# An eight-core transformer block: c loaded first, scaled chunks written back to PSUM, another pass order, exponentials 1,024 wide

### What is the reference?

```python
# x: 2,048 x 512, 32 heads of 64, of which the last 2 are global (causal over all keys)
mod = silu(c) @ wmod                      # sa, ca, ga, sb, cb, gb
h = layernorm(x) * (1 + ca) + sa
q, k, v = h @ Wq.T, h @ Wk.T, h @ Wv.T    # rope on q and k
out_local  = sliding_window_attention(q[:30], k[:30], v[:30])   # blocks of 256, 128 keys back
out_global = softmax(causal(q[30:] @ k[30:].T / 8)) @ v[30:]
x = x + ga * (concat(out_local, out_global) @ Wo.T + bo)
h = layernorm(x) * (1 + cb) + sb
x = x + gb * (sparsify_2to4(silu(h @ w_gate) * (h @ w_up)) @ w_down)
```

### What was edited?

ScalarE and VectorE share the making of hT0 in another way: ScalarE writes the scaled chunk back into its PSUM bank (turned_full), and VectorE subtracts the high part from that, behind all scales and behind the preparation of mod_cols. The load of c moves ahead of those of x_first, and the wait ahead of the loads of w_mod is dropped. Own heads take the low-by-high pass last for all four chunks. The exponentials of the global heads go from sixteen of up to 512 columns to eight of up to 1,024; those of the first query tile stand ahead of and at unit V 0 1, which itself stands one step later; the split of Q1 on ScalarE stands at KT 3.

```diff
@@ -177,15 +177,15 @@
 BEFORE = [("H", 0), ("H", 1), ("G", 0, 0), ("U",), ("Q", 0, 0), ("Q", 0, 1), ("K", 0, 0), ("K", 0, 1), ("QT",), ("KT", 0), ("K", 0, 2),
           ("G", 1, 0), ("G", 1, 1), ("G", 2, 0), ("KT", 1), ("G", 2, 1), ("G", 3, 0), ("KT", 2), ("G", 3, 1)]
 
-G_LEAD = [("S", 0, 3), ("S", 0, 0), ("V", 0, 0), ("KT", 3), ("S", 0, 1), ("S", 0, 2), ("V", 0, 1), ("S", 1, 3), ("S", 1, 0), ("S", 1, 1),
+G_LEAD = [("S", 0, 3), ("S", 0, 0), ("V", 0, 0), ("KT", 3), ("S", 0, 1), ("S", 0, 2), ("S", 1, 3), ("V", 0, 1), ("S", 1, 0), ("S", 1, 1),
           ("S", 1, 2), ("V", 0, 2)]
 G_STEPS = [u for u in G_LEAD if u[0] == "S"]
 G_ROWS = 4
 
 G_TURNS = 16
 
-G_EXPS_IN_LEAD = {("V", 0, 1): [(hd, 0, ch) for hd in range(2) for ch in range(4)], ("S", 1, 2): [(0, 1, 0), (0, 1, 1)]}
-G_EXP_AFTER = {0: (0, 1, 2), 1: (0, 1, 3), 2: (1, 1, 0), 4: (1, 1, 1), 6: (1, 1, 2), 8: (1, 1, 3)}
+G_EXPS_IN_LEAD = {("S", 0, 2): [(0, 0, 0), (0, 0, 1)], ("V", 0, 1): [(1, 0, 0), (1, 0, 1)], ("S", 1, 2): [(0, 1, 0)]}
+G_EXP_AFTER = {0: (0, 1, 1), 2: (1, 1, 0), 6: (1, 1, 1)}
 G_EXPS = [e for u in G_LEAD for e in G_EXPS_IN_LEAD.get(u, [])] + list(G_EXP_AFTER.values())
 G_SIDE = {9: [("TK", 0)], 11: [("TQ", 0)], 14: [("AG",)]}
 
@@ -326,7 +326,7 @@
         moments = sb("moments", [P, GT, 2, 3], F32R, hold)
         g_least = sb("g_least", [P, OWN, 2, 4], F32, hold)
         g_neg = sb("g_neg", [P, OWN, 2], F32, hold)
-        g_den = sb("g_den", [P, OWN, 2, 4], F32, hold)
+        g_den = sb("g_den", [P, OWN, 2, 2], F32, hold)
         g_total = sb("g_total", [P, G_ROWS], F32, hold)
         g_inverse = sb("g_inverse", [P, G_ROWS], F32, hold)
         ag = sb("ag", [P, OWN * P], F32, hold)
@@ -410,7 +410,7 @@
         wc_high, wc_low, joint_step, rows_ready = sem("wc_high"), sem("wc_low"), sem("joint_step"), sem("rows_ready")
         mod_first_loaded, cols_ready = [sem(f"mod_first_loaded{i}") for i in range(HC)], sem("cols_ready")
         low_rows_step = sem("low_rows_step")
-        t_done, t_high, t_shift, t_read = sem("t_done"), sem("t_high"), sem("t_shift"), sem("t_read")
+        t_done, t_high, t_full, t_read = sem("t_done"), sem("t_high"), sem("t_full"), sem("t_read")
         moments_step, moments_turned, moments_copied, table_scaled = sem("moments_step"), sem("moments_turned"), sem("moments_copied"), sem("table_scaled")
         ident_ready, silu_ready, eps_ready = sem("ident_ready"), sem("silu_ready"), sem("eps_ready")
         gate_step, gate_ready, scale_ready = sem("gate_step"), sem("gate_ready"), sem("scale_ready")
@@ -447,7 +447,6 @@
         def moments_bank(k):
             return (ps_s + ps_p)[k - 1]
 
-        less_shift = turn[:, :, :, :].rearrange("p r i n -> p (r i) n")
 
         g_rows = turn[:, 0, 0, 0:OWN * P]
 
@@ -505,10 +504,10 @@
                 def load_x_turned(k):
                     sp.dma_start(raw_rows(k), x_turned[k - 1, :, :, :]).then_inc(x_raw_loaded[k], 16)
 
+                sp.dma_start(silu_c[:, :], c_rep).then_inc(c_loaded, 16)
                 for i in range(GT):
                     sp.dma_start(xg_tile(0, i), x_groups[0, :, i, :]).then_inc(x_first_loaded[i], 16)
-                sp.dma_start(silu_c[:, :], c_rep).then_inc(c_loaded, 16)
-                sp.wait_ge(x_first_loaded[0], 16)
+
                 def load_mod(c):
                     sp.dma_start(w_mod[:, c, :, :], wmod_first[c, :, :, :]).then_inc(mod_first_loaded[c], 16)
 
@@ -661,6 +660,11 @@
                     act.wait_ge(t_done, c + 1)
                     act.wait_ge(scale_ready, c + 1)
                     nc.scalar.activation(hT0_hi[:, c, :], t_bank(c)[:, :], ACT.Identity, bias=modc[:, c:c + 1], scale=modc[:, HC + c:HC + c + 1]).then_inc(t_high, 1)
+
+                def turned_full(c):
+
+                    act.wait_ge(t_high, c + 1)
+                    nc.scalar.activation(t_bank(c)[:, :], t_bank(c)[:, :], ACT.Identity, bias=modc[:, c:c + 1], scale=modc[:, HC + c:HC + c + 1]).then_inc(t_full, 1)
 
                 def joint_high():
 
@@ -740,8 +744,12 @@
                 turned_high(0)
                 turned_high(1)
                 w.high(act, "G")
+                turned_full(0)
+                turned_full(1)
                 turned_high(2)
                 turned_high(3)
+                turned_full(2)
+                turned_full(3)
                 w.high(act, "Q0")
                 joint_high()
                 side(("H", 0))
@@ -773,12 +781,12 @@
                 side(("G", 3, 1))
                 w.high(act, "K1", (side_done, last_use("K1")))
 
-                def g_exponent(hd, qt, ch):
+                def g_exponent(hd, qt, half):
 
                     act.wait_ge(g_min, qt + 1)
-                    part = prob_g[hd][qt][:, 4 * P * ch:4 * P * ch + g_width(qt, ch)]
+                    part = prob_g[hd][qt][:, 8 * P * half:8 * P * half + 4 * P + g_width(qt, 2 * half + 1)]
                     nc.scalar.activation(part, part, ACT.Exp, bias=g_neg[:, qt, hd:hd + 1], scale=-1.0,
-                                         accum_out=g_den[:, qt, hd, ch:ch + 1]).then_inc(g_exp, 1)
+                                         accum_out=g_den[:, qt, hd, half:half + 1]).then_inc(g_exp, 1)
 
                 def g_weights_high(n):
                     width = len(g_blocks(n)) * P
@@ -790,7 +798,7 @@
                 for u in G_LEAD:
                     if u[0] != "S":
                         side(u)
-                    if u == ("V", 0, 1):
+                    if u == ("KT", 3):
                         w.high(act, "Q1", (side_done, last_use("Q1")))
                     for e in G_EXPS_IN_LEAD.get(u, []):
                         g_exponent(*e)
@@ -964,8 +972,8 @@
                         if u in BANK_HELD_BY:
                             pe.wait_ge(side_read, NUMBER[BANK_HELD_BY[u]] + 1)
                     rows, weights, n = (hT0_hi, hT0_lo), w.parts("G"), 0
-                    for a, b, half in [(a, b, half) for half in range(2) for a, b in ((0, 0), (0, 1), (1, 0))]:
-                        for c in (2 * half, 2 * half + 1):
+                    for a, b, cs in ((0, 0, (0, 1)), (0, 1, (0, 1)), (0, 0, (2, 3)), (0, 1, (2, 3)), (1, 0, range(HC))):
+                        for c in cs:
                             if (a, b) == (0, 0):
                                 pe.wait_ge(t_high, c + 1)
                                 w.wait_high(pe, "G", c)
@@ -1075,7 +1083,7 @@
 
                 def g_turn(n):
                     hd = n // 8
-                    pe.wait_ge(g_exp, G_EXPS.index((hd, 1, n % 8 // 2)) + 1)
+                    pe.wait_ge(g_exp, G_EXPS.index((hd, 1, n % 8 // 4)) + 1)
                     if n >= 4:
                         pe.wait_ge(g_pt_lo, n - 3)
                     for b, (t, qt) in enumerate(g_blocks(n)):
@@ -1259,15 +1267,10 @@
                         dve.wait_ge(moments_step, 2 * k - 1)
                         nc.vector.tensor_tensor(moments[:, :, :, 2], mv[:, group, :], f32(moments[:, :, :, 0]), ALU.subtract).then_inc(moments_step, 1)
 
-                def turned_shift(c):
-
-                    dve.wait_ge(t_high, c + 1)
-                    nc.vector.tensor_scalar(less_shift[:, c, :], f32(hT0_hi[:, c, :]), modc[:, c:c + 1], None, ALU.subtract).then_inc(t_shift, 1)
-
                 def turned_low(c):
 
-                    dve.wait_ge(t_shift, c + 1)
-                    nc.vector.scalar_tensor_tensor(hT0_lo[:, c, :], t_bank(c)[:, :], modc[:, HC + c:HC + c + 1], less_shift[:, c, :], ALU.mult, ALU.subtract).then_inc(t_read, 1)
+                    dve.wait_ge(t_full, c + 1)
+                    nc.vector.tensor_tensor(hT0_lo[:, c, :], t_bank(c)[:, :], f32(hT0_hi[:, c, :]), ALU.subtract).then_inc(t_read, 1)
 
                 def joint_lows():
 
@@ -1411,21 +1414,15 @@
                 dve.wait_ge(silu_ready, 1)
                 first_modulation(0)
                 first_modulation(1)
-                turned_shift(0)
-                turned_shift(1)
                 w.low_on_vector(dve, "G")
-                turned_low(0)
-                turned_low(1)
                 first_modulation(2)
                 first_modulation(3)
                 dve.wait_ge(scale_ready, HC)
-                turned_shift(2)
-                turned_low(2)
-                turned_shift(3)
-                turned_low(3)
                 shifts, scales = [modc[:, i * HC:(i + 1) * HC].rearrange("p (c a) -> p c a", a=1).broadcast_to([P, HC, 3]) for i in range(2)]
                 nc.vector.tensor_scalar(mod_cols[:, :, 0, :], scales, -1.0, None, ALU.mult).then_inc(cols_ready, 1)
                 nc.vector.tensor_copy(mod_cols[:, :, 1, :], shifts).then_inc(cols_ready, 1)
+                for c in range(HC):
+                    turned_low(c)
                 side(("H", 0))
                 side(("H", 1))
                 joint_lows()
@@ -1499,8 +1496,10 @@
                 for u in G_LEAD:
                     if u[0] == "S":
                         g_row_max(u[1], u[2])
-                    else:
```

(3 more changed lines are left out.)

### What does the profiler show before the change?

One profiled execution on the slowest core, in us unless ns is written; L12 is line 12 of the kernel. 1 busy time (PEld: TensorE's weight loads), 2 busy tenths in 40 slices (PEclk: granted clock), 3 DMA queues, 4 the chain that ended last, 5 costly groups with the idle time before them and its releaser, 6 DMA issues. The chain is left out here.

```text
span 358.1 us, 5758 instructions; the slowest of 8 cores (355.0 to 358.1 us)
## 1 busy us (share of the span) xinstructions
PE 321.8 (90%) x1843; PEld 264.2 (74%) x1843; DVE 289.2 (81%) x758; ACT 219.2 (61%) x464; POOL 137.0 (38%) x88
## 2 busy tenths in 40 slices
PE   0369998997699899999999999999898899999995
PEld 0347887874498688788888888887686678888883
DVE  1699987667477999889978899878868588898984
ACT  1656055644994777876788678798766437654310
POOL 0009973485200278572573518465674000000000
PEclk9998999999999999999999999999989898899999
DMA  6999077533002932802054223423213049643001
GB/s 155 330 352 327 10 234 209 198 120 117 0 2 76 272 119 73 256 14 77 4 198 126 117 68 134 153 92 130 78 57 117 2 135 297 221 167 121 3 1 59
DMA packets 9966, 46.71 MB, mean 130 GB/s; under 512 B 976, under 2 KB 2512, under 8 KB 5968
## 3 DMA queue, kind: packets, MB, share of 16 engines
q1 hardware_dynamic: 8784, 42.15, 35.6%
q10 hardware_dynamic: 1152, 4.19, 3.7%
HBM read 45.82 MB, written 0.52 MB: 129 GB/s over the span
## 5 line engine op out<-in xcount | busy, mean ns | idle before, releaser
L141 POOL TENSOR_TENSOR w_lo<-w_raw,w_hi 128x1024 fp32r<-128x1024 f32 (+1 forms) x34 | 77.7, 2309 | 38.6 <-ACT w_hi L129 38.6
L852 ACT ACTIVATE prob<-prob,negmax 128x256 f32<-128x256 f32 (+1 forms) x60 | 33.4, 562 | 14.6 <-DVE negmax L1523 14.6
L129 ACT ACTIVATE w_hi<-w_raw 128x1024 fp32r<-128x1024 f32 (+1 forms) x38 | 36.8, 1015 | 0.0
L939 PE MATMUL side<-w_hi,hT_hi 128*128 128x512 f32 (+2 forms) x128 | 35.2, 398 | 1.0 <-DVE k_lo L1398 0.9
L1523 DVE CUSTOM_DVE_ANT_0 prob<-ps_s,mask_sb 128x256 f32<-128x256 f32 (+1 forms) x60 | 27.1, 487 | 10.8 <-PE ps_s L1128 10.4
L571 POOL TENSOR_TENSOR k_tok<-rope_parts 128x512 f32<-128x512 f32 (+1 forms) x12 | 15.2, 1263 | 49.6 <-DVE rope_parts L1294 49.6
L939 PE MATMUL side<-w_lo,hT_hi 128*128 128x512 f32 (+2 forms) x128 | 32.4, 374 | 0.0
L939 PE MATMUL side<-w_hi,hT_lo 128*128 128x512 f32 (+2 forms) x128 | 32.3, 374 | 0.0
L811 ACT ACTIVATE pt_hi<-ps_p 128x512 fp32r<-128x512 f32 (+2 forms) x44 | 21.4, 523 | 16.1 <-PE ps_p L1148 16.1
L939 PEld LDWEIGHTS side<-w_lo,hT_hi 128*128 128x128 f32 x128 | 23.5, 189 | 4.0
L939 PEld LDWEIGHTS side<-w_hi,hT_lo 128*128 128x128 f32 x128 | 23.4, 188 | 4.0
(11 more groups left out here) (299 smaller groups left out, 875.7 us busy)
## 6 DMA issues: line engine op xcount, KB each, us to landing
w_raw<-wo SPq DMA_DIRECT2D x4, 1024.0 KB, 4.7
w_raw<-wq SPq DMA_DIRECT2D x3, 1024.0 KB, 5.8
w_raw<-wk SPq DMA_DIRECT2D x3, 1024.0 KB, 14.3
x_raw<-x_turned SPq DMA_DIRECT2D x3, 1024.0 KB, 12.8
xg<-x_groups SPq DMA_DIRECT2D x3, 1024.0 KB, 7.1
w_raw<-wv SPq DMA_DIRECT2D x3, 1024.0 KB, 5.6
w_late_raw<-wd SPq DMA_DIRECT2D x3, 1024.0 KB, 6.6
w_mod<-wmod_first SPq DMA_DIRECT2D x4, 512.0 KB, 10.7
```

The source lines that it names most:

```text
L129: self.nc.scalar.activation(self.parts(u)[0][:, part, 0:n], raw[:, part, 0:n], ACT.Copy).then_inc(self.hi_done, 1)
L141: self.nc.gpsimd.tensor_tensor(self.parts(u)[1][:, part, 0:n], self.raw_place(u)[0][:, part, 0:n], f32(self.parts(u)[0][:, part, 0:n]), AL ...
L852: nc.scalar.activation(row, row, ACT.Exp, bias=negmax[:, c:c + 1], scale=-1.0, accum_out=den[:, c:c + 1]).then_inc(exped, 1)
L939: last = nc.tensor.matmul(out, left[a][:, c, left_cols], right[b][:, c, right_cols], start=(n == 0), stop=(not more and n == 3 * n_chunks ...
```

### How fast was the old version?

| | |
|---|---|
| time, median of 3 runs | 360.83 us (360.41 to 361.14) |
| the profiled execution's own time | 359.87 us |
| its span, slowest core (all: 355.0 to 358.1) | 358.1 us |
| busy share of the span: PE, DVE, ACT, POOL | 90%, 81%, 61%, 38% |
| PE busy, 40 to 60 us | 18.77 of 20 us |
| PE busy, 80 to 90 and 90 to 100 us | 7.78 and 6.69 of 10 us |
| ACT busy, 90 to 100 us | 10.00 of 10 us |
| PE busy, 100 to 120 us | 19.92 of 20 us |
| granted TensorE clock, 22 to 26 and 26 to 30 us | 0.95 and 0.62 |
| the shift subtracted from hT0_hi (DVE, line 1265), each of 4 | 485 ns |
| a chunk scaled to its high part (ACT, line 663), each of 4 | about 778 ns |

### Did it help?

Run time went down by 1.0%.

The changed kernel took 357.54 us (357.21 to 358.01) beside 360.99 us for the kernel before on the same chip: a ratio of 0.990, 95% interval 0.9878 to 0.9922. Timed again on another chip it took 358.57 against 361.25 us: 0.9933, 0.9907 to 0.996. The times named are medians of all executions, of which a few, most of them of the kernel before, took up to 8% longer with one die at a lower granted clock; the ratios leave these out, and without them the kernel before took 360.83 and 361.06 us, which puts the gain at 3.3 and 2.5 us.

What follows compares the result with a forecast made beforehand. TensorE was taken to bound nearly all of the kernel. The start's 1.5 us and the global heads' 2.3 us sum to 3.8 us, less some 0.3 us in later waits: 357.3 us, range 355.5 to 359.3.

Steps and rivals of the forecast that it cites:

- With c first the square root follows the statistics at once: Start: ScalarE, no longer idle 8.40 us for c, takes the square root sooner; rows land somewhat later; 0.9 us gained.
- Own heads, the first projections, end about 2.5 us sooner: Start: own heads, ending at 28.29 us before, end about 2.5 us sooner; only their last matmuls wait for low parts.
- ScalarE's four added passes move the weight split of Q0 back: Start: four ScalarE passes of 0.78 us, two within a wait, move Q0's weight split back some 0.4 us against the rest.
- GpSimd's splits gain only 0.6 us: Start: GpSimd's splits come only 0.6 us sooner and may hold back some of the gain of own heads.
- 1.5 us of the start is left at 78 us: Start: of all its savings, 1.5 us in all is counted at 78 us.
- The global heads gain 2.3 us: Global heads: exponentials, table load and Q1 split fill ScalarE's 4.96 us wait, and TensorE waits less; 2.3 us gained.
- the first turn of their weights stands behind one wide exponential: Global heads: one wide exponential is left before the first turn, which starts near 92.8 instead of 95.61 us.
- 0.3 us is lost in later waits on VectorE: Later in the kernel: some 0.3 us of the summed gain is lost in waits on VectorE.
- The way to the other side: Start: c and unguarded w_mod loads delay rows over 2 us; start loses 3 us, time 361.8 us; slower given 0.06.

### Why the prediction of 357.3 us held, and which of its steps did not

The main cause of the gain is that ScalarE's exponentials of the global heads no longer stand in front of TensorE. With that part of the change alone (places and width of the exponentials, with the order of the units around them) the kernel took 358.67 us, beside 361.25 before and 358.57 for the whole change on the same chip. The other part, the start alone (c first, write-back, pass order), took 359.39 beside 360.63 us on another chip. Beside the global heads it added 0.10 us in the time of the slowest core, which is less than these runs can resolve, and 0.5 us in the mean span of a core. What the prediction said, step by step:

- *With c first the square root follows the statistics at once, and the rows land a little later: 0.9 us.* Right. The statistics were ready 0.94 us later (11.36 against 10.42 us, median of the cores), and yet TensorE's first turn began 0.80 us sooner.
- *Own heads, the first projections, end about 2.5 us sooner, by c first, the write-back and the new pass order together.* They did not: by the median of the cores they ended at 26.75 instead of 27.60 us, 0.85 sooner, and that is the 0.80 us of the first turn of x. The prediction had left out TensorE's clock. In both kernels the granted clock fell to about half there on six of the eight cores (0.50 to 0.57 over a stretch of 2 us). Where it stayed at 1.00, own heads took 11.46 us from the first turn instead of 12.27; on the others 12.5 to 13.6 against 12.9 to 13.4. Ahead of the third chunk TensorE had waited 1.95 us on core 7, where the clock fell, and 1.99 us on core 2, where it did not. The changed kernel on core 7 and on core 2 (stretch, its length, busy us and instructions of TensorE, its weight loads, VectorE, ScalarE and GpSimd, granted clock, DMA share, GB/s):

```profile
22.00:24.00 2.00, 1.69 (x6) 1.52 (x6) 1.92 (x4) 2.00 (x4) 0.00 (x0) 0.50 1.10 366
24.00:26.00 2.00, 2.00 (x11) 2.00 (x10) 0.47 (x1) 2.00 (x4) 1.20 (x1) 0.80 0.95 332
```

```profile
22.00:24.00 2.00, 1.64 (x9) 1.64 (x10) 1.92 (x4) 2.00 (x4) 0.00 (x0) 1.00 0.99 345
24.00:26.00 2.00, 2.00 (x16) 2.00 (x15) 0.35 (x1) 2.00 (x4) 1.32 (x1) 1.00 0.97 369
```

- *ScalarE's four added passes move the weight split of Q0 back by some 0.4 us against the rest; GpSimd's splits gain only 0.6 us and may hold some of the gain back; 1.5 us of the start is left at 78 us.* The direction was right, the sizes were not, and this is the term that failed: KT 3, at 78 us, came 0.65 us sooner by the median. The last chunk was scaled 1.32 us sooner after the first turn of x (7.89 instead of 9.21 us), but two of the added passes, 1.41 us, stand between it and the split of Q0, which began 9.89 us after the first turn in both kernels. So GpSimd's first split began 11.02 and 11.03 us after it: only the 0.8 us of c first reached GpSimd, and nothing of the write-back. Core 6 before, whose first turn of x is at 15.07, and core 7 after, with it at 13.76:

```profile
24.28 0.78 ACT L663 ACTIVATE hT_hi<-ps_p,modc 128x512 fp32r<-128x512 f32 x1 [0.45 <-DVE modc L1307]
...
24.95 2.00 ACT L129 ACTIVATE w_hi<-w_raw 128x1024 fp32r<-128x1024 f32 x2
...
26.09 4.75 POOL L141 TENSOR_TENSOR w_lo<-w_raw,w_hi 128x1024 fp32r<-128x1024 f32 x2 [24.58 <-ACT w_hi L129]
```

```profile
22.33 1.41 ACT L667 ACTIVATE ps_p<-ps_p,modc 128x512 f32<-128x512 f32 x2
...
23.66 2.00 ACT L129 ACTIVATE w_hi<-w_raw 128x1024 fp32r<-128x1024 f32 x2
...
24.80 4.76 POOL L141 TENSOR_TENSOR w_lo<-w_raw,w_hi 128x1024 fp32r<-128x1024 f32 x2 [23.29 <-ACT w_hi L129]
```

  From there VectorE and GpSimd also stop one another, in the kernel before as in the changed one. Core 7 and core 2 of the changed kernel show the two ways it goes, with GpSimd's second split of K0 ahead of VectorE's xT_lo. Core 7, GpSimd and then VectorE:

```profile
35.22 2.40 POOL L141 TENSOR_TENSOR w_lo<-w_raw,w_hi 128x1024 fp32r<-128x1024 f32 x1
```

```profile
35.84 2.86 DVE L1285 TENSOR_TENSOR xT_lo<-x_raw,xT_hi 128x1024 fp32r<-128x1024 f32 x1
```

  Core 2, GpSimd and then VectorE:

```profile
35.10 4.04 POOL L141 TENSOR_TENSOR w_lo<-w_raw,w_hi 128x1024 fp32r<-128x1024 f32 x1
```

```profile
35.73 1.20 DVE L1285 TENSOR_TENSOR xT_lo<-x_raw,xT_hi 128x1024 fp32r<-128x1024 f32 x1
...
42.26 1.79 DVE L1265 CAST moments<-mv 128x8 fp32r<-128x8 f32 x1
```

  Where GpSimd's instruction takes its 2.40 us, VectorE's takes 2.86; where VectorE's takes 1.20, GpSimd's takes 4.04. The cast of core 2 takes 1.79 us beside a subtraction of GpSimd, and 0.14 on core 7, behind GpSimd's. On the two cores whose clock had stayed at 1.00, the 0.81 us that own heads gained came back as a longer wait of TensorE for that split: 2.19 and 2.20 us, where the two such cores before waited 1.37 and 1.38. On four of the others TensorE waited 0.5 to 1.0 us for VectorE's rope products at 44 us. Whatever own heads took, the first matmul on rows of x_turned began 33.1 to 33.6 us after the first turn of x on every core, before and after. That GpSimd's unmoved list and these stops use up the gain fits all traces, but no run isolated it: none put the added passes behind the split of Q0, and with half of a split, 2.4 us, moved from GpSimd to VectorE, the kernel took 361.35 us because VectorE then came late. The Trainium skill, "SBUF — State Buffer", section "SBUF: two separate sides", says that a VectorE instruction with two SBUF inputs and a GpSimd instruction that reads SBUF take one shared pair of ports in turn, each for its whole length. By that rule the trace agrees: 1.20 or 2.86 us for the same instruction.
- *The global heads gain 2.3 us; the first turn of their weights stands behind one wide exponential.* Right. From KT 3 the first turn comes 2.65 us sooner, and to the end of the values it takes 31.68 instead of 34.11 us, 2.43 less, since the values themselves take 15.65 instead of 15.06 us. With the exponentials and units at their old places, but wide, it took 33.63 us and the kernel 360.10; with narrow ones at the new places 32.79 us and 359.04. So taking back the early place costs 1.95 us and taking back the width 1.11, and each is worth 0.63 us less without the other. The width matters less ahead of the first turn (0.29 us) than between the turns (0.98 us). The prediction had not counted the turns.
- *0.3 us is lost in later waits on VectorE.* The size was off: the end of the feed-forward part, from its first down matmul, took 49.54 instead of 48.94 us, 0.6 more, with the global heads changed alone 49.55 us, with the start alone 49.31. Two waits of TensorE after 300 us, on core 7, show part of it:

```profile
PE side L1830 <- ACT f_hs_hi L1731: 0.9, 1, 0.9
PE ps_t L1776 <- DVE w_lo L150: 0.4, 1, 0.4
```

  In the kernel before the first stands on no core, and the second on two, with 0.2 and 0.3 us. What delays ScalarE and VectorE there was not tried.
- *The way to the other side, c delaying the rows by over 2 us.* It did not come: the delay was 0.94 us.

That the number agreed (3.5 us forecast, 3.45 measured) was luck in part. The stretches of the traces add up to less, 0.65 + 2.43 - 0.6 = 2.5 us, and so does the second chip (2.68 us): the start brought less than half of its 1.5 us, the later loss was twice as large, and the first chip showed more than the stages account for. One possible source lies in the clock, below.

### What carries over to other kernels?

Ask of an engine's list not only what it does but what it waits for ahead of work that is ready: moving four exponentials, a weight split and a table load into a wait of 4.96 us was worth more than making the exponentials cheaper. And an early gain on one engine counts only if the engines that the next stretch hangs on start sooner too: count each engine's next piece of work from one common point (here GpSimd's first split, 11.02 and 11.03 us after the first turn of x) before crediting the gain. Compare cores by their median and not one core with another: own heads ended 2.03 us sooner from core 6 to core 7, and 0.85 us sooner by the median. Time the parts of a change side by side: the same kernel, with the global heads alone, gained 1.76 us on one chip and 2.58 on another.

### What did the runs show of the hardware that was not expected?

TensorE's granted clock fell to half (0.50: 1.2 of 2.4 GHz) behind the idle time ahead of the first turn of the global weights, on some cores only. Core 7 and then core 6 of the kernel before (columns as in the stretches above; the last but two is the granted clock):

```profile
92.00:94.00 2.00, 0.39 (x2) 0.00 (x0) 0.00 (x0) 2.00 (x7) 0.00 (x0) 1.00 0.00 0
...
96.00:98.00 2.00, 1.43 (x7) 1.06 (x6) 1.69 (x3) 2.00 (x7) 0.00 (x0) 0.50 0.00 0
98.00:100.00 2.00, 2.00 (x11) 2.00 (x11) 0.83 (x3) 1.82 (x5) 0.00 (x0) 0.50 0.00 0
```

```profile
94.00:96.00 2.00, 0.39 (x4) 0.39 (x5) 0.00 (x0) 2.00 (x7) 0.00 (x0) 1.00 0.00 0
96.00:98.00 2.00, 1.14 (x11) 0.90 (x9) 1.15 (x2) 2.00 (x7) 0.00 (x0) 1.00 0.00 0
98.00:100.00 2.00, 1.72 (x15) 1.75 (x16) 1.20 (x3) 2.00 (x5) 0.00 (x0) 1.00 0.00 0
```

Both cores were idle about as long ahead of that turn (2.15 and 2.17 us). On core 7 the global values took 16.80 us from the first to the last; on core 6 they took 15.06. With the start changed alone four of eight cores took 16.8 to 17.1 us. In the nine profiled executions with wide or early exponentials all cores of one kernel took the same within 0.05 us. So in these traces the change also takes away a loss of 1.7 to 2.0 us that struck single cores, and since the time is that of the slowest core, some of the gain can lie there; how much was not measured. The Trainium skill, "TensorE: Matmul & The Clock Gate", section "Part 1: The HAM clock gate", says that the array's clock is halved when the engine has been idle and is restored under load. The trace agrees on core 7 (0.50, and 0.96 from 102 to 104 us), and shows with core 6 (1.00) that 2.17 us of idle time need not bring it.

VectorE's 128x12 preparation of columns (mod_cols) took 1.91 us beside a split of GpSimd and 0.18 us ahead of it.
